# Experts' first layer as seven half-size products in place of eight

**Profiler page.** One profiled execution on the slowest core, in us unless ns is written; L12 is line 12 of the kernel. 1 busy time (PEld: TensorE's weight loads), 2 busy tenths in 40 slices (PEclk: granted clock), 3 DMA queues, 4 the chain that ended last, 5 costly groups with the idle time before them and its releaser, 6 DMA issues. The chain is left out here.

```text
span 5616.5 us, 210478 instructions
## 1 busy us (share of the span) xinstructions
PE 4926.5 (88%) x94490; PEld 3061.8 (55%) x94491; DVE 3016.7 (54%) x7342; ACT 1939.6 (35%) x3079; POOL 944.3 (17%) x941
## 2 busy tenths in 40 slices
PE   5899999889898899898998964899999999999990
PEld 2555555555555555555555541266666666666660
DVE  6778677776776776777877638711111111111116
ACT  3445444444444444454444410021121122122113
POOL 0000000000000000000000000144545454554540
PEclk9999999998898999999999965599999999999995
DMA  1001001000001000000100001122222222222227
GB/s 32 19 24 30 23 23 30 20 30 22 20 22 30 20 29 24 23 27 23 30 23 23 27 18 19 43 37 49 40 50 55 36 52 40 50 57 34 41 34 240
DMA packets 211371, 206.77 MB, mean 37 GB/s; under 512 B 57313, under 2 KB 199714, under 8 KB 210466
## 3 DMA queue, kind: packets, MB, share of 16 engines
q0 software_dynamic: 57984, 69.29, 7.9%
q1 hardware_dynamic: 135970, 108.67, 6.5%
q10 hardware_dynamic: 16640, 16.78, 0.9%
HBM read 107.08 MB, written 85.49 MB: 34 GB/s over the span
## 5 line engine op out<-in xcount | busy, mean ns | idle before, releaser
L1462 PE MATMUL bank<-gathered_T,w1s 128*128 128x512 f32 x2048 | 891.8, 593 | 7.0 <-issue 3.4
L1472 PE MATMUL bank<-w2s,hidden_T 128*128 128x256 f32 x4096 | 894.7, 379 | 0.0
L1429 ACT ACTIVATE hidden_T<-bank,b_expert 128x512 f32<-128x512 f32 x512 | 351.8, 687 | 1436.4 <-PE bank L1462 1436.4
L1472 PEld LDWEIGHTS bank<-w2s,hidden_T 128*128 128x128 f32 x4096 | 773.2, 190 | 102.5
L1462 PEld LDWEIGHTS bank<-gathered_T,w1s 128*128 128x128 f32 x2048 | 389.1, 190 | 473.3 <-issue 470.4
L1125 POOL MEMSET tri<- 128x128 f32 x1 | 0.2, 210 | 3371.0 <-POOLq L336 3371.0
L1392 DVE COPY gathered_T<-bank 128x512 f32<-128x512 f32 x128 | 88.5, 692 | 787.5 <-PE bank L1444 773.4
L1399 DVE TENSOR_TENSOR result_rows<-bank,b2s 128x512 f32<-128x512 f32 x128 | 88.5, 692 | 765.2 <-PE bank L1472 765.2
L1351 POOL DMA_INDIRECT sum_rows<-result_rows,block_index_out x256 | 403.0, 1574 | 110.5 <-issue 60.1
L911 PE MATMUL bank<-xT_and_z_out,ctrlW 128*128 128x512 f32 x768 | 384.0, 624 | 7.6 <-issue 7.5
L911 PE MATMUL bank<-np,p20W 128*128 128x512 f32 x768 | 378.2, 621 | 10.4 <-issue 5.1
(11 more groups left out here) (283 smaller groups left out, 7611.6 us busy)
## 6 DMA issues: line engine op xcount, KB each, us to landing
x<-L_attn_hidden SPq DMA_DIRECT2D x33, 512.0 KB, 4.0
out_squares<-L_attn_hidden SPq DMA_DIRECT2D x32, 512.0 KB, 3.7
x_rows<-x SPq DMA_DIRECT2D x32, 512.0 KB, 3.8
sum_rows<-x SPq DMA_DIRECT2D x32, 512.0 KB, 5.2
sums<-sum_rows SPq DMA_DIRECT2D x16, 1024.0 KB, 7.6
out<-sums ACTq DMA_DIRECT2D x16, 1024.0 KB, 5.6
w1s<-L_ffn_w SPq DMA_DIRECT2D x8, 1024.0 KB, 4.9
w2s<-L_ffn_w SPq DMA_DIRECT2D x8, 1024.0 KB, 7.5
```

The lines of the kernel that those rows point to most:

```text
L1429: nc.scalar.activation(hT[:, j, m, :], ring["h", j, m][:, :], ACT.Gelu, bias=b1e[:, par, m:m + 1]).then_inc(hT_ready, 1)
L1462: ins = nc.tensor.matmul(ps[:, :], w1s[:, par, k, m * P:(m + 1) * P], xgT[:, j, k, :], start=k == 0, stop=k == 1)
L1472: ins = nc.tensor.matmul(ps[:, i * D:(i + 1) * D], hT[:, j, m, s0:s0 + P], w2s[:, par, m, :], start=m == 0, stop=m == MT - 1)
```

**Timings so far.**

- median of 3 runs: 5583.21 us
- lowest and highest: 5580.59 and 5597.23 us
- span of the profiled execution: 5616.5 us
- TensorE matmul busy: 4926.5 us, 88%
- TensorE weight load busy (overlaps matmul): 3061.8 us, 55%
- VectorE busy: 3016.7 us, 54%
- ScalarE busy: 1939.6 us, 35%
- GpSimd busy: 944.3 us, 17%

**Reference program.**

```python
disp = jnp.zeros((E, cap, D), x.dtype).at[e_flat, p_flat].add(x_rep * kmask[:, None])
h = jax.nn.gelu(jnp.einsum('ecd,edh->ech', disp, w1) + b1[:, None, :], approximate=False)
y = jnp.einsum('ech,ehd->ecd', h, w2) + b2[:, None, :]
yk = y[e_flat, p_flat]
```

**Modification.** For each block the operands of the first layer are cut in two by two: the weights by the sum's index (k) and by the hidden values (i), the rows by k and by halves of 256 rows. The product is made by the seven-product form of Strassen's identity in place of eight half-size products. VectorE makes four sums of the weights for each expert (128x512 each, at the expert's change) and four sums of the turned rows for each block (128x256 each). TensorE works through two parts (`mm`) of seven products, each of two matmuls of 256 columns, into three banks for each part; several products are added in PSUM to what is there once it has been read. ScalarE copies the first product from PSUM. VectorE makes five sums of 128x512 for each part, three of them into `hidden_T`, where ScalarE applies Gelu in place; one quarter goes from PSUM through Gelu. The transposes have two banks of their own, the second layer's results go to banks 0 and 2, and the ring of banks is gone. VectorE's loops over experts are written out, with the last pair of each expert's blocks outside the loop and the next expert's weight sums before it.

```diff
+        MADE = [(0, 1), (0, 6), (0, 5), (0, 2), (0, 7), (1, 1), (0, 4), (1, 6), (0, 3), (1, 5), (1, 7), (1, 2), (1, 4), (1, 3)]
+        ACT_READ = [(0, "p1"), (0, "c11"), (1, "p1"), (1, "c11")]
+        DVE_READ = [(0, "u2"), (0, "u3"), (0, "c22"), (1, "u2"), (0, "c21"), (0, "c12"), (1, "u3"), (1, "c22"), (1, "c21"), (1, "c12")]
+        GELU = [(0, "c11"), (0, "low"), (0, "c12"), (1, "c11"), (1, "low"), (1, "c12")]
...
+                def weight_sums(e):
+                    par = e % 2
+                    a11, a12 = w1s[:, par, 0, 0:HID // 2], w1s[:, par, 1, 0:HID // 2]
+                    a21, a22 = w1s[:, par, 0, HID // 2:], w1s[:, par, 1, HID // 2:]
+                    s1, s2, s3, s4 = (w1c[:, par, i, :] for i in range(4))
+                    dve.wait_ge(w_loaded[par], e // 2 * 48 + 48)
+                    V.tensor_tensor(s1, a21, a22, ALU.add).then_inc(w1c_step, 1)
+                    V.tensor_tensor(s3, a11, a21, ALU.subtract)
+                    dve.wait_ge(w1c_step, 2 * e + 1)
+                    V.tensor_tensor(s2, s1, a11, ALU.subtract).then_inc(w1c_step, 1)
+                    dve.wait_ge(w1c_step, 2 * e + 2)
+                    V.tensor_tensor(s4, a12, s2, ALU.subtract).then_inc(w1c_ready, 1)
+                def turned_block(n, q):
...
+                    V.tensor_tensor(t1, b12, b11, ALU.subtract).then_inc(xgc_ready, 1)
+                    V.tensor_tensor(t3, b22, b12, ALU.subtract).then_inc(xgc_ready, 1)
+                    dve.wait_ge(xgc_ready, n * 4 + 1)
+                    V.tensor_tensor(t2, b22, t1, ALU.subtract).then_inc(xgc_ready, 1)
+                    dve.wait_ge(xgc_ready, n * 4 + 3)
+                    V.tensor_tensor(t4, b21, t2, ALU.subtract).then_inc(xgc_ready, 1)
+                def combine(n, j, mm, what):
+                    beta, gamma = bank(mm, 1)[:, :], bank(mm, 2)[:, :]
+                    if what == "u2":
+                        dve.wait_ge(act_read, now(ACT_READ, n, (mm, "p1")))
+                        dve.wait_ge(made, after(MADE, n, (mm, 6)))
+                        ins = V.tensor_tensor(u2[:, mm, :], beta, p1[:, mm, :], ALU.add)
+                    elif what == "u3":
+                        dve.wait_ge(made, after(MADE, n, (mm, 7)))
+                        ins = V.tensor_tensor(u3[:, mm, :], beta, p1[:, mm, :], ALU.add)
+                    elif what == "c22":
+                        dve.wait_ge(dve_read, now(DVE_READ, n, (mm, "u3")))
+                        ins = V.tensor_tensor(hidden(j, mm, 1, 1), pair_of(gamma), pair_of(u3[:, mm, :]), ALU.add)
+                    elif what == "c21":
+                        dve.wait_ge(made, after(MADE, n, (mm, 4)))
+                        ins = V.tensor_tensor(hidden(j, mm, 1, 0), pair_of(beta), pair_of(p1[:, mm, :]), ALU.add)
+                    else:
+                        dve.wait_ge(made, after(MADE, n, (mm, 3)))
+                        ins = V.tensor_tensor(hidden(j, mm, 0, 1), pair_of(gamma), pair_of(u2[:, mm, :]), ALU.add)
+                    ins.then_inc(dve_read, 1)
+                def body(e, pair, j):
+                    par, n = e % 2, pair * 2 + j
+                    for mm, what in DVE_READ:
+                        combine(n, j, mm, what)
+                    turned_block(n + 1, 1 - j)
...
+                turned_block(0, 0)
+                weight_sums(0)
+                for e in range(E):
+                    with dve.Fori(0, BPE // 2 - 1) as i:
+                        for j in range(2):
+                            body(e, i + e * (BPE // 2), j)
+                    if e + 1 < E:
+                        weight_sums(e + 1)
+                    for j in range(2):
+                        body(e, (e + 1) * (BPE // 2) - 1, j)
...
+                    def first(mm):
+                        act.wait_ge(dve_read, before(DVE_READ, n, (mm, "c21")))
+                        act.wait_ge(made, after(MADE, n, (mm, 1)))
+                        A(p1[:, mm, :], bank(mm, 0)[:, :], ACT.Copy).then_inc(act_read, 1)
+                    def c11(mm):
+                        act.wait_ge(made, after(MADE, n, (mm, 2)))
+                        for i in range(2):
+                            ins = A(hT[:, j, 2 * mm + i, 0:HW], bank(mm, 0)[:, i * HW:(i + 1) * HW], ACT.Gelu, bias=bias(2 * mm + i))
+                        ins.then_inc(act_read, 1)
+                        act.wait_ge(act_read, now(ACT_READ, n, (mm, "c11")))
+                        act.sem_inc(hT_ready, 1)
+                    def low(mm):
+                        act.wait_ge(dve_read, now(DVE_READ, n, (mm, "c21")))
+                        for m in range(HM + 2 * mm, HM + 2 * mm + 2):
+                            ins = A(hT[:, j, m, :], hT[:, j, m, :], ACT.Gelu, bias=bias(m))
+                        ins.then_inc(hT_ready, 1)
+                    def c12(mm):
+                        act.wait_ge(dve_read, now(DVE_READ, n, (mm, "c12")))
+                        for m in range(2 * mm, 2 * mm + 2):
+                            ins = A(hT[:, j, m, HW:], hT[:, j, m, HW:], ACT.Gelu, bias=bias(m))
+                        ins.then_inc(hT_ready, 1)
+                    first(0)
+                    c11(0)
+                    first(1)
+                    low(0)
+                    c12(0)
+                    c11(1)
+                    low(1)
+                    c12(1)
...
+                def product(n, j, par, mm, what):
+                    x = lambda k, half: xgT[:, j, k, half * HW:(half + 1) * HW]
+                    t = lambda i: xgc[:, j, i, :]
+                    def a(k, i, m):
+                        return w1s[:, par, k, (i * HM + m) * P:(i * HM + m + 1) * P]
+                    def s(i, m):
+                        return w1c[:, par, i, m * P:(m + 1) * P]
+                    role, left, right = {
+                        1: (0, lambda m: a(0, 0, m), x(0, 0)), 2: (0, lambda m: a(1, 0, m), x(1, 0)),
+                        6: (1, lambda m: s(1, m), t(1)), 7: (1, lambda m: s(2, m), t(2)), 4: (1, lambda m: a(1, 1, m), t(3)),
+                        5: (2, lambda m: s(0, m), t(0)), 3: (2, lambda m: s(3, m), x(1, 1))}[what]
+                    first = what in (1, 6, 5)
+                    for i in range(2):
+                        ins = nc.tensor.matmul(bank(mm, role)[:, i * HW:(i + 1) * HW], left(2 * mm + i), right,
+                                               start=first and i == 0, stop=True, skip_group_check=True)
+                    ins.then_inc(made, 1)
+                def free_for(n, mm, what):
+                    if what == 1:
+                        pe.wait_ge(act_read, before(ACT_READ, n, (mm, "c11")))
+                        if mm == 0:
+                            pe.wait_ge(biased, n * 2 + 1)
+                    elif what == 6:
+                        pe.wait_ge(dve_read, before(DVE_READ, n, (mm, "c21")))
+                    elif what == 5:
+                        pe.wait_ge(dve_read, before(DVE_READ, n, (mm, "c12")))
+                        if mm == 0:
+                            pe.wait_ge(biased, n * 2 + 2)
+                    elif what == 2:
+                        pe.wait_ge(act_read, now(ACT_READ, n, (mm, "p1")))
+                    elif what == 7:
+                        pe.wait_ge(dve_read, now(DVE_READ, n, (mm, "u2")))
+                    elif what == 4:
+                        pe.wait_ge(dve_read, now(DVE_READ, n, (mm, "u3")))
+                    else:
+                        pe.wait_ge(dve_read, now(DVE_READ, n, (mm, "c22")))
+                    pe.sem_inc(passed, 1)
...
+                    for mm, what in MADE:
+                        if (mm, what) == (1, 4):
+                            turn(n + 1, pair + j, 1 - j)
+                        free_for(n, mm, what)
+                        product(n, j, par, mm, what)
...
-                    for m in range(MT):
-                        ps = ring.take(pe, pair, ("h", j, m))
-                        for k in range(2):
-                            ins = nc.tensor.matmul(ps[:, :], w1s[:, par, k, m * P:(m + 1) * P], xgT[:, j, k, :], start=k == 0, stop=k == 1)
```

More of the change, by code:

```diff
@@ L1264, in experts @@
         MT = HID // P
+        HM = MT // 2
         BPE = CAP // (P * SPB)
         W = SPB * P
+        HW = W // 2
         PAIR = 16 * SPB
@@ L1269, in experts @@
         w1s, w2s = sb("w1s", P, 2, 2, HID), sb("w2s", P, 2, MT, D)
+        w1c = sb("w1_sums", P, 2, 4, HID // 2)
         b2s = sb("b2s", P, 2, D)
@@ L1277, in experts @@
         xgT = sb("gathered_T", P, 2, 2, W)
+        xgc = sb("gathered_sums", P, 2, 4, HW)
         hT = sb("hidden_T", P, 2, MT, W)
+        p1, u2, u3 = (sb(f"product_{n}", P, 2, W) for n in ("one", "u2", "u3"))
         ysb = sb("result_rows", P, 2, SPB, D)
@@ L1283, in experts @@
         gathered = [sem(f"gathered{i}") for i in range(2)]
-        xgT_ready, hT_ready, y_ready = sem("xgT_ready"), sem("hT_ready"), sem("y_ready")
```

(125 more changed lines are left out.)

**Predicted.** TensorE was taken to bound the experts' stage, busy 298.86 of 300 us. 64 x (1.7 - 0.45) = 80 us saved, 11 + 3 lost, so 66 us, to 5518 us; range 5485 to 5580.

**Outcome.** Change in run time: -1.4%.

The change makes the kernel faster: 5528.16 us (median of 4 runs, 5511.69 to 5536.88) against 5587.61 us for the kernel before (median of 4, 5580.59 to 5597.23). The ratio is 0.986, with a 95% interval of 0.9827 to 0.9894; the quotient of the two medians alone is 0.989, at the upper end of that interval.

The account below looks back on a forecast made before the run.

Parts of the forecast that it names:

- Seven eighths of the first layer, 1.7 us a block: Experts' first layer on TensorE: 56 records of 256 columns at 0.218 us, 12.2 us in place of 13.90, 1.7 us less.
- The wait of product 4 for the sum u3, 0.3 to 0.5 us a block: First layer: only one product (0.87 us) covers a 0.69 us sum and two hand-overs; 0.3 to 0.5 us stall every block.
- The weight sums of the next expert, 7 x 1.6 us: At each of seven expert changes, four weight sums (2.8 us) precede the block's first sum; TensorE waits about 1.6 us.
- The start, 3 us: Before the first block of the experts' stage: about 3 us more.
- The way to end slower: First layer: fourteen guarded products block early weight loads, 2.8 us a block less 1.7 saved; 70 us more, 5653 us; slower 0.11.
- What VectorE and ScalarE do for it stays hidden: Experts' blocks: added work mostly hides; VectorE about 12 us in a block of 27, ScalarE two copies more.

**Why the prediction was right.**

**The main cause.** The kernel is faster because TensorE, which has no slack in the experts' stage, no longer makes the eighth half-size product. With that product made again (one of the seven made twice in each part, everything else of the change kept) the kernel took 5650.51 us against 5618.48 us for the kernel before on the same chip, and the stage went from 1747.7 to 1852.0 us, past the 1817.8 us of before. (The stage runs from the first transposes to the start of the last second layer.) So all of the gain hangs on the count of products. What came with it cost time on balance: the kernel before, with its first layer cut to the same 64 records of 256 columns a block, had a stage of 1823.1 us, 28.9 us less than the kernel with the new sums, banks and order and the same 64 records.

**Seven eighths of the first layer, 1.7 us a block: right in kind, 0.1 us high.** The prediction took 56 records of 256 columns at the pace of the second layer's. With all eight products at the narrow width the first layer took 13.81 us in place of 13.73, so the width costs 0.08 us. Seven eighths of 13.81 are 12.08, and 12.09 us is what was measured with product 4 made one place later, where TensorE no longer stalls. The step is 1.64 us a block, not 1.7; I had divided busy times (13.90, 13.98) whose modelled ends reach into the next group, where starts to starts give 13.73 and 12.09. The Trainium skill, in the section "Back-to-back issue gap" of the page "TensorE: Matmul & The Clock Gate", gives the gap of an isolated matmul at the full clock as one part that grows with the columns and a fixed one of about 2.5 ns, and for a stream of weight loads and matmuls it gives other spacings, shorter than that at 512 columns. By its formula for the isolated gap the 32 more records of a block would cost an estimated 0.08 us. The trace agrees with the formula: 0.08 us. The shorter spacing shows in no row of this float32 stream, whose 32 records of 512 columns start 0.429 us apart.

**The wait of product 4 for the sum u3, 0.3 to 0.5 us a block: right in place, too large.** (u3 is the sum that VectorE makes from product 7's bank; product 4 goes to the same bank once it has been read.) It is 0.25 us: with product 4 made one place later in TensorE's order the first layer took 12.09 us in place of 12.34, and the stage was 16.4 us shorter, where 64 times 0.25 are 16. The 1.03 us between the starts of the product in between and of product 4 are, within the rounding, 0.17 us by which product 7's records reach into that product, 0.04 to the start of the sum, 0.69 for the sum, and 0.14 from its end to product 4. The product in between covers 0.87 of them. The late weight load shows as 0.07 us more to the next start, where the prediction took a whole exposed load.

**The weight sums of the next expert, 7 x 1.6 us: right.** They stand in VectorE's order ahead of u2, its first sum in a block, which product 7 needs; this comes two blocks ahead of each change of expert. With the sums moved into VectorE's idle time the stage was 11.2 us shorter. The prediction had 11.

**The start, 3 us: too small.** The first block's matmuls start 7.62 us after the first transposes, where they did 2.81 us before (3615.57 - 3607.95 against 3635.47 - 3632.66): 4.8 us for the row sums and the weight sums of the first block. The prediction left the row sums out. Of this, the weight sums need not all be exposed. They are made last, after the rows have been turned:

```profile
3609.10 0.69 DVE L1416 COPY gathered_T<-bank 128x512 f32<-128x512 f32 x1 [13.76 <-PE bank L1544]
...
3614.18 0.69 DVE L1410 TENSOR_TENSOR w_sums<-w1s,w_sums 128x512 f32<-128x512 f32 x1
```

VectorE was idle for 13.76 us before the copy, and the first expert's weights and biases had landed at about 3606.7 us (the last issued at 3597.33, 9.4 us to landing). Making the four weight sums in that idle time was not tried. The first block also gains only 0.2 us in its first layer, 15.3 us in place of 15.5. Its first products ran at a granted clock of 0.50, the lower of the two levels (1.2 GHz): 0.50 from 3615 to 3618 us and 0.57 from 3618 to 3622, then 1.00; before, it was 0.61 from 3635 to 3640 us, then 1.00. Ahead of them TensorE had been idle for 5.66 us, where it had been for 0.87. From the first transposes to the first second layer the kernel after takes 23.80 us in place of 19.18, 4.6 us more.

**Not in the sum at all:** at each change of expert TensorE already stood still before, and now does so longer. From start to start of the second layers the seven intervals with a change are longer than the others by 8.0 us in total before and by 10.3 us after. The wait there is listed as 8.6 us for VectorE's result rows, but the bank that the next matmul needs had been read some 7 us before (at the first change, 3829.66 to 3830.35, and the wait ends at 3837.51). Another wait must have ended last; both kernels wait at this place for the expert's last matmul. What makes it 2.3 us longer is not shown.

**The sum.** The starts of the second layers lie 28.42 us apart before and 27.03 after, where no expert changes and no u2 is late: 1.40 us, and 63 such intervals are 88.0 by the unrounded values. Of that 10.9 go to the seven waits for u2, 2.3 to the longer wait at the changes, and 4.6 at the start: 70.2 us, where the stage shows 70.1. The prediction had 66 us. That it came so near is in part luck: it took some 13 us too much for the stall of each block, and against that some 4 too much for the seven eighths and some 4 too little for the start and the changes. The whole time fell by 59.5 us by the medians of the first comparison, and by 0.0106 to 0.0173 of 5587.6 us, 59 to 97 us, by the interval. So the 10 us between 5518 forecast and 5528.16 measured say little of the mechanism; the stage and its parts do.

**The way to end slower,** that fourteen guarded products (each with a wait for its bank ahead of it) would keep TensorE from loading weights ahead and cost 70 us, did not happen. In the kernel with product 4 moved, all fourteen guards stand and the groups of a block still start 0.865 us apart. Where the buffer is free in time, a guard in front of four records costs nothing that the trace shows. Where it is not, the weight load is late too: that of product 4 begins at 4033.65, 0.11 us after the end of the sum that it waits for. The Trainium skill, in the section "Step-by-step: what each phase is for" of the same page, says that TensorE takes weight loads ahead of running matmuls, if they go to row groups that are free or to a weight buffer in the background. The trace agrees here: weight loads of 190 ns each begin 0.21 us ahead of their matmul (4031.57 against 4031.78), under records that start 216 ns apart.

**What VectorE and ScalarE do for it stays hidden,** but for these waits. In the window from 3900 to 4200 us VectorE went from 41.24 to 134.72 us busy in 300, ScalarE from 63.77 to 87.54, and of the ten sums of 0.69 us for each block only u3 always, and u2 two blocks ahead of a change of expert, made TensorE wait.

What stays open is a small thing: what follows the start of the last second layer took 162.1, 161.7, 161.9 and 163.7 us in the four profiles with the change, and 166.1 and 166.6 us in the two without. In the kernel after, the first half of the last block is scaled while TensorE makes the second, and the last scatter is prepared 1.71 us after the last bias begins in place of 2.44. That is 0.7 us of some 4; the rest was not looked into.

**What to carry to other kernels.**

Where TensorE has no slack and other engines have much, as here, seven products for eight can pay nearly their full eighth even at matmuls of 256 columns: 1.64 us of 13.73 a block, where an eighth is 1.72. The gain is then lost or kept in the order: for each product that waits for a sum, count the work that lies between, and leave more than the sum and its hand-overs. Here one place more in a list was worth 16 us, and moving seven small pieces of work into idle time 11 us. When whole times scatter by more than the effect, compare the stage between two instructions that both kernels have.

**What the runs showed of the hardware.**

- The whole time scatters far more than the stage. With the same code ahead of it, the first routing matmul began at 3380.1 to 3441.7 us in the six profiled executions, a range of 61.6 us, nearly as much as the change is worth. The stage agreed with what its parts add up to within about 1 us each time. In the stretch from 2300 to 3300 us, in the attention, the mean granted clock was between 0.90 and 0.93 in these executions. It was 0.90 in the one whose attention ended last, but 0.91 in the one whose attention ended first, so this stretch alone does not put them in order. From 3900 to 4200 us, in the experts' stage, where TensorE hardly pauses, it was 1.00 in all six.
- Table loads doubled without a cost. ScalarE now goes from the copy of the first product to Gelu and back in each block, and the kernel after has 16 table loads of 1283 ns ahead of the copies and 16 ahead of Gelu, where the kernel before had 16 ahead of Gelu. The loads stand in some blocks only (none between 3823 and 4043 us), and the second layers start 27.02 or 27.03 us apart with them and without. They fall into time in which ScalarE would wait for TensorE: with one such load right after the copy, Gelu still began when its product was done. These are rows of ScalarE's timeline from the kernel after; the product that this Gelu reads began on TensorE at 4059.68 and the next at 4060.54.

```profile
4058.15 0.60 ACT L1494 ACTIVATE product_one<-bank 128x512 f32<-128x512 f32 x1 [11.34 <-PE bank L1564]
4058.77 1.28 ACT L1499 ACT_TABLE_LOAD   x1
...
4060.74 0.84 ACT L1499 ACTIVATE hidden_T<-bank,b_expert 128x256 f32<-128x256 f32 x2 [0.69 <-PE bank L1564]
```
